# Text attention with scores by key: the shift added by TensorE, exp into transposed probabilities, sums by products with ones

**Trace summary.** One profiled execution on the slowest core, in us unless ns is written; L12 is line 12 of the kernel. 1 busy time (PEld: TensorE's weight loads), 2 busy tenths in 40 slices (PEclk: granted clock), 3 DMA queues, 4 the chain that ended last, 5 costly groups with the idle time before them and its releaser, 6 DMA issues. The chain is left out here.

```text
span 533.8 us, 9990 instructions; the slowest of 8 cores (528.6 to 533.8 us)
## 1 busy us (share of the span) xinstructions
PE 385.5 (72%) x3486; PEld 281.1 (53%) x3486; DVE 402.3 (75%) x1018; ACT 252.4 (47%) x785; POOL 190.3 (36%) x188
## 2 busy tenths in 40 slices
PE   0168568868688688766869868396979787878366
PEld 0168455657565577555757657253645444444142
DVE  3758466888998889978899878836899979883322
ACT  1210236856878367775687737136323622330011
POOL 3407003431267312473124731202665446552100
PEclk9997987899988797998997879658986999897555
DMA  7988149321060320292202040000000000000001
GB/s 113 175 190 212 30 106 265 84 70 26 8 164 2 65 49 12 78 209 48 76 3 77 1 130 22 0 2 0 2 1 0 1 1 1 0 2 0 0 1 38
DMA packets 18433, 30.23 MB, mean 57 GB/s; under 512 B 3300, under 2 KB 12107, under 8 KB 18384
## 3 DMA queue, kind: packets, MB, share of 16 engines
q1 hardware_dynamic: 18192, 29.20, 22.9%
q0 software_dynamic: 192, 0.39, 1.1%
HBM read 28.97 MB, written 0.50 MB: 55 GB/s over the span
## 5 line engine op out<-in xcount | busy, mean ns | idle before, releaser
L899 POOL TENSOR_TENSOR probs<-probs,den 128x384 f32<-128x384 f32 x64 | 57.3, 916 | 77.6 <-DVE den L733 77.6
L1869 POOL TENSOR_TENSOR y<-y,cstate 128x328 f32<-128x328 f32 x48 | 56.9, 1185 | 75.5 <-DVE cstate L1806 74.9
L545 ACT ACTIVATE probs<-txt_bank,neg_max 128x128 f32<-128x128 f32 x192 | 68.0, 375 | 6.4 <-PE txt_bank L371 6.2
L1603 ACT ACTIVATE decay<-dt,a_neg 128x326 f32<-128x326 f32 x48 | 27.0, 566 | 71.8 <-DVE state L1798 71.8
L1395 PE MATMUL bank<-u,wC 128*128 128x328 f16 (+1 forms) x240 | 46.3, 328 | 17.9 <-DVE cstate L1806 17.9
L1395 PE MATMUL bank<-u,wB 128*128 128x328 f16 (+1 forms) x240 | 47.1, 332 | 2.8 <-DVE inp L1786 2.8
L1798 DVE TENSOR_TENSOR_SCAN state<-decay,inp 128x328 f32<-128x328 f32 x48 | 42.2, 880 | 0.6 <-ACT decay L1603 0.4
L739 DVE COPY pT<-txt_bank 128x384 f32<-128x384 f32 x64 | 32.9, 550 | 12.4 <-PE txt_bank L371 12.1
L1395 PEld LDWEIGHTS bank<-u,wC 128*128 128x128 f16 (+1 forms) x240 | 23.2, 104 | 36.2 <-DVE cstate L1806 25.4
L545 ACT ACTIVATION_READ_ACCUMULATOR probs<-txt_bank,neg_max 128x1 f32 x192 | 41.1, 214 | 0.0
L381 PE MATMUL txt_bank<-pT,v_sb 128*32 128x128 f32 x384 | 22.2, 297 | 20.4 <-DVE pT L739 20.4
(11 more groups left out here) (273 smaller groups left out, 924.4 us busy)
## 6 DMA issues: line engine op xcount, KB each, us to landing
tok_w<-in_tok_w SPq DMA_DIRECT2D x5, 729.0 KB
w_qkv_raw<-in_wqkv SPq DMA_DIRECT2D x12, 240.0 KB
w_raw<-in_w SPq DMA_DIRECT2D x12, 192.0 KB
w_raw<-in_w SPq DMA_DIRECT2D x4, 576.0 KB
stage<-in_wB SPq DMA_DIRECT2D x12, 192.0 KB
stage<-in_wC SPq DMA_DIRECT2D x12, 192.0 KB
w_qkv_raw<-in_wqkv SPq DMA_DIRECT2D x4, 480.0 KB
w_raw<-in_w SPq DMA_DIRECT2D x4, 384.0 KB
```

Source lines behind the costliest of these rows:

```text
L545: last = nc.scalar.activation(probs[:, r, i, :], bank[r][:, i * S:(i + 1) * S], ACT.Exp, bias=neg_max[:, r, i:i + 1], accum_out=sums[:, r, ...
L899: nc.gpsimd.tensor_tensor(probs[:, r], probs[:, r], den[:, 1, r].unsqueeze(2).to_broadcast([P, 3, S]), ALU.mult).then_inc(s_norm, 1)
L1603: nc.scalar.activation(decay[:, n % 2, :, 1:], dt[:, j, segment(n)].rearrange("p (s t) -> p s t", s=2)[:, :, 1:], ACT.Exp, scale=a_neg[:, ...
L1869: nc.gpsimd.tensor_tensor(total, total, cstate[:, n % 2, :], ALU.add).then_inc(s_acc, 1)
```

**Starting point.**

| | before |
|---|---|
| median of 3 runs | 536.56 us |
| lowest | 536.48 us |
| the profiled execution | 535.64 us |
| its span, slowest core | 533.8 us |
| spans of all cores | 528.6 to 533.8 us |
| mean granted clock of TensorE, die 0 and die 1 | 0.849 and 0.858 |
| busy: TensorE, VectorE, ScalarE, GpSimd | 385.5, 402.3, 252.4, 190.3 us |

**Reference program.**

```
for l in range(L):
    q, k, v = heads(h @ Wq[l] + bq[l]), heads(h @ Wk[l] + bk[l]), heads(h @ Wv[l] + bv[l])
    scores = where(allowed, q @ k.T / sqrt(16), -1e9)      # band of +-64, mask, padding
    a = softmax(scores) @ v
    h = layer_norm(h + a @ Wo[l] + bo[l], ln1_s[l], ln1_b[l])
    f = gelu(h @ W1[l] + b1[l])
    h = layer_norm(h + f @ W2[l] + b2[l], ln2_s[l], ln2_b[l])
```

**Patch.** Queries stay on the partitions only for the maxima, which now come from scores made of the high part of k alone. GpSimd adds the key bias and the negative maximum into a bf16 tile, `shift`; TensorE transposes it by a product into PSUM and adds k and q upon it, so that scores lie by key with the shift in them. ScalarE does one exp of 128 x 768 straight into the transposed probabilities. TensorE multiplies these with v and, into the other half of the same bank, with ones, so that the denominators come spread over the rows of the output; the padding keys are added by a product with a row. ScalarE makes the reciprocal as exp(-ln), and VectorE normalises the output of 96 x 256 as it leaves PSUM. Rows with no key are handled by a q of zeros (`valid`). Beside it, x is transposed in 32 bits and split after the transposition, v is copied by ScalarE, k and q have two buffers, the FFN's two products use two sets of banks in turn, GpSimd adds the bias of the second FFN product to h, weight preparation of the next layer stands later in VectorE's order, and the tables of ScalarE are loaded by hand. The diff, cut to its core:

```diff
+        def ffn1_banks(w):
+            return (bank[5][:], bank[0][:, 0:256]) if w % 2 == 0 else (bank[1], bank[2][:, 0:256])
+        def ffn2_out(w):
+            return bank[3 if w % B == 1 else 6][:, 0:D]
...
+                def x_transposed(n, u):
+                    if n:
+                        pe.wait_ge(s_xl, n)
+                    nc.tensor.transpose(bank[7][:, 0:S], H[:, u, 0:P], ident[:])
+                    nc.tensor.transpose(bank[7][0:D1, S:2 * S], H[:, u, P:D], ident[:]).then_inc(s_xT, 1)
...
                 def scores(g):
...
                     for r0 in (0, 2):
+                        if g:
+                            pe.wait_ge(s_exp, 2 * (g - 1) + r0 // 2 + 1)
                         for r in (r0, r0 + 1):
-                            if g:
-                                pe.wait_ge(s_exp, 4 * (g - 1) + r + 1)
                             nc.tensor.matmul(bank[r][:, 0:3 * S].rearrange("p (i s) -> p i s", i=3), ident_bf[:],
                                              key_bias[:, u:u + 1, :].to_broadcast([P, 3, S]), start=True, stop=True)
                         for i in range(3):
-                            for part in range(2):
-                                for r in (r0, r0 + 1):
-                                    at = slice(32 * ROW_GROUP[r], 32 * ROW_GROUP[r] + 32)
-                                    last = nc.tensor.matmul(bank[r][:, i * S:(i + 1) * S], q16[at, i, :], k16[at, part, i, :],
-                                                            start=False, stop=(part == 1), skip_group_check=True)
+                            for r in (r0, r0 + 1):
+                                at = slice(32 * ROW_GROUP[r], 32 * ROW_GROUP[r] + 32)
+                                last = nc.tensor.matmul(bank[r][:, i * S:(i + 1) * S], q16[at, g % 2, i, :], k16[at, g % 2, 0, i, :],
+                                                        start=False, stop=True, skip_group_check=True)
                         last.then_inc(s_sc, 1)
...
+                def scores_by_key(g, r0):
+                    pe.wait_ge(s_ke, g + 1)
+                    pe.wait_ge(s_qv, g + 1)
+                    pe.wait_ge(s_shift, 4 * g + r0 + 2)
                     for i in range(3):
-                        last = nc.tensor.transpose(bank[6 + r % 2][:, i * S:(i + 1) * S], probs[:, r, i, :], ident[:])
-                    last.then_inc(s_pTp, 1)
...
+                        for r in (r0, r0 + 1):
+                            nc.tensor.matmul(bank[r][:, i * S:(i + 1) * S], shift[:, r, i, :], ident_bf[:], start=True, stop=True)
+                        for part in range(2):
+                            for r in (r0, r0 + 1):
+                                at = slice(32 * ROW_GROUP[r], 32 * ROW_GROUP[r] + 32)
+                                last = nc.tensor.matmul(bank[r][:, i * S:(i + 1) * S], k16[at, g % 2, part, i, :], q_valid[at, g % 2, i, :],
+                                                        start=False, stop=(part == 1), skip_group_check=True)
+                    last.then_inc(s_scT, 1)
...
+                def outputs(g):
+                    u = g % B
+                    pe.wait_ge(s_qh, g + 1)
+                    if g:
+                        pe.wait_ge(s_oTe, g)
+                    if g and u == 0:
+                        pe.wait_ge(f_c, g)
+                    nc.tensor.matmul(bank[6][0:OD, :].rearrange("p (a t s) -> p a t s", a=2, t=2), ones_row[:], pad_row[:, 0:2 + u:1 + u].unsqueeze(2).to_broadcast([1, 2, 2, S]), start=True, stop=True)
+                    for half in range(2):
+                        pe.wait_ge(s_exp, 2 * g + half + 1)
+                        for odd in range(2):
+                            for den in range(2):
+                                for c, pair in enumerate(PAIR_TILES[half]):
+                                    r = next(r for r in range(4) if 2 * pair + odd in HEADS_OF_GROUP[r])
+                                    i = HEADS_OF_GROUP[r].index(2 * pair + odd)
+                                    at = slice(DH * odd, DH * odd + 2 * DH)
+                                    out = bank[6][32 * c:32 * (c + 1), (2 * den + half) * S:(2 * den + half + 1) * S]
+                                    last = nc.tensor.matmul(out, ones_v[:, at] if den else v_sb[:, g % 2, pair, at], probsT[:, r, i, :],
+                                                            start=False, stop=(odd == 1), skip_group_check=True)
                     last.then_inc(s_pv, 1)
...
                     if l:
                         ffn2(g - 1)
                     attn_x_transposed(g + 2)
+                    scores_by_key(g, 0)
+                    scores_by_key(g, 2)
                     for u in range(B):
-                        attention_unit(g + u)
+                        if u + 1 < B:
+                            scores(g + u + 1)
+                        else:
+                            ffn_x_transposed(g + 1)
+                        outputs(g + u)
+                        if u + 2 < B:
+                            project_kv(g + u + 2)
+                        elif u + 1 < B:
+                            ffn_x_transposed(g)
+                        if u + 1 < B:
+                            scores_by_key(g + u + 1, 0)
+                        if u + 2 < B:
+                            project_q(g + u + 2)
+                        elif u + 1 < B:
+                            ffn1(g, (0, 4))
+                        else:
+                            ffn1(g, (4, NF))
+                            ffn1(g + 1)
+                        if u + 3 < B:
+                            attn_x_transposed(g + u + 3)
+                        if u + 1 < B:
+                            scores_by_key(g + u + 1, 2)
+                        project_o(g + u)
                     ffn_x_transposed(g + 2)
-                    project_o(g + LAST)
...
+                def x_high(n):
+                    act.wait_ge(s_xT, n + 1)
+                    if n >= 2:
+                        wait_last_reader(n - 2)
+                    nc.scalar.copy(xT16[:, n % 2, 0, :], bank[7][:, 0:S])
+                    nc.scalar.copy(xT16[0:D1, n % 2, 2:4, :],
+                                   bank[7][0:D1, S:2 * S].unsqueeze(1).to_broadcast([D1, 2, S])).then_inc(s_xh, 1)
...
+                def probabilities(g, r0):
+                    act.wait_ge(s_scT, 2 * g + r0 // 2 + 1)
                     if g:
...
+                        act.wait_ge(s_pv, g)
+                    nc.scalar.activation(probsT[:, r0:r0 + 2].rearrange("p r i s -> p r (i s)"), score[:, r0:r0 + 2, 0:3 * S],
+                                         ACT.Exp).then_inc(s_exp, 1)
...
+                def denominators(g):
+                    act.wait_ge(s_pv, g + 1)
                     if g:
...
-                def probabilities(g, r):
-                    if g:
-                        act.wait_ge(s_pTp, 4 * (g - 1) + r + 1)
-                    for i in range(3):
-                        last = nc.scalar.activation(probs[:, r, i, :], bank[r][:, i * S:(i + 1) * S], ACT.Exp,
-                                                    bias=neg_max[:, r, i:i + 1], accum_out=sums[:, r, i:i + 1])
-                    last.then_inc(s_exp, 1)
...
+                        act.wait_ge(s_oTe, g)
+                    nc.scalar.activation(r_den[:].rearrange("p t s -> p (t s)"), bank[6][0:OD, 2 * S:4 * S], ACT.Ln).then_inc(s_rd, 1)
+                    act.wait_ge(s_rd, 2 * g + 1)
+                    nc.scalar.activation(r_den[:], r_den[:], ACT.Exp, scale=-1.0).then_inc(s_rd, 1)
...
+                    load_table(nc, EXP_AND_LN)
+                    probabilities(g, 0)
+                    probabilities(g, 2)
...
+                    for u in range(B - 1):
+                        denominators(g + u)
+                        if u + 2 < B:
+                            high_kv(g + u + 2)
+                        else:
+                            x_high(ffn_nth(g))
+                        probabilities(g + u + 1, 0)
+                        if u + 2 < B:
+                            high_qv(g + u + 2)
+                        if u + 3 < B:
+                            x_high(attn_nth(g + u + 3))
+                        probabilities(g + u + 1, 2)
+                        if u == 1 and l + 1 < L:
+                            weights.attn_high(act, l + 1)
+                        if u == 2 and l:
+                            ssm_weights.make_high(act, 2 * l - 2)
+                    x_high(ffn_nth(g + 1))
+                    denominators(g + LAST)
+                    load_table(nc, GELU_SET)
...
+                def x_low(n):
+                    dve.wait_ge(s_xh, n + 1)
+                    nc.vector.tensor_tensor(xT16[:, n % 2, 1, :], bank[7][:, 0:S], xT16[:, n % 2, 0, :], ALU.subtract)
+                    nc.vector.tensor_tensor(xT16[D1:P, n % 2, 2, :], bank[7][0:D1, S:2 * S], xT16[0:D1, n % 2, 3, :],
```

(189 more changed lines are left out.)

431 lines of the change are left out of this document (146 added, 285 removed).

**Effect.** Slower: a run takes 4.9% more time than it did.

| | before | after |
|---|---|---|
| median | 537.09 us (10 runs) | 563.64 us (10 runs) |
| ratio to before | | 1.0489, 95% interval 1.0462 to 1.0516 |
| span of the slowest core, profiled execution | 533.8 us | 562.8 us |
| last FFN norm of layer 0, 1, 2, 3 starts at | 148.4, 216.1, 282.1, 338.5 us | 145.9, 223.3, 302.0, 370.6 us |

The kernel became 4.9% slower. The fourth line is read from VectorE's timeline (the last write of H in each layer). Layer 0 ends 2.5 us earlier than before; layers 1, 2 and 3 take 77.4, 78.7 and 68.6 us where they took 67.8, 66.0 and 56.4. After the text encoder nothing is lost: 192 us remain after it, where 195 us remained.

The account below looks back on a forecast made before the run. VectorE paced the text stretch (215.56 of 250 us); TensorE, at some 213 us after about +17, would become the limit. At 92% busy the stretch loses 18 us; taking about 17 gave 519.5 us, range 503 to 534.

Parts of the forecast that it names:

- the stalls at a layer's end: Text stretch: stalls where VectorE prepared weights ahead of copies were to go, letting TensorE be denser than VectorE was.
- 92% busy: TensorE's forecast busy share in the text stretch, giving about 232 us, 18 us less; at 86% it would be 248 us.
- TensorE's sum: Net change of TensorE's work in the text stretch: about +17 us on 195.84, to some 213 us.
- The shift products and the scores by key: Added TensorE work in attention: 192 shift products of 128 columns, +18.0 us, and scores by key, +18.8 us.
- The padding rows: TensorE's products for padding keys, counted within the sum of about +17 us without a size of their own.
- The first scores: TensorE's scores for the maxima lose their second part, forecast to save 9.4 us.
- the value products and products with ones: In attention on TensorE, products with ones were to double the value products, adding 22.2 us.
- the transposes of x: On TensorE, two transposes of x instead of five products, counted within the +17 us without a size of their own.
- the limit that was forecast: In the text stretch TensorE, at some 213 us, was to replace VectorE, falling to about 155 us, as the limit.
- keep its load: GpSimd in the text stretch: 64 shifts of the shape of the 64 normalisations (57.3 us) leave its load unchanged.
- The strongest way to a slower time: In attention, five engines pass work on the same banks and TensorE idles; about 550 us; any slower result had 0.12.
- a round through five engines: Scores, maxima, GpSimd shift, second scores, exp on the same banks; 2 us more in each of 16 units if slow.

**Why the prediction was wrong.**

The forecast was 519.5 us, 17 us faster; the change measured 563.64 us against 537.09, a ratio of 1.0489 (1.0462 to 1.0516).

**Main cause.** The change was made slower by where it left other work in the in-order queues: new waits for late transfers and weight preparation took the place of the waits that it removed. TensorE's idle time in the text encoder stayed at 60 us (59.7 before, 59.8 after) while its busy time rose by 31.9 us. A part of that rise comes of the waits too, since TensorE started again at the lower clock behind them (granted clock 0.50 after waits of 4.04 and 8.08 us). Four moves of such work, with the new attention itself untouched, took 35.7 us off: from 563.64 to 527.91 us, a ratio to before of 0.9828 (0.9738 to 0.9918). On the slowest core TensorE's idle time fell by 18.2 us with them and its busy time by 16.8.

**Step that failed: that the stalls at a layer's end go and TensorE can be denser than VectorE was, 92% busy.** It was 80% busy (236.2 of 296 us; 77% before). The density was argued from bank pairs and interleaving, with no look at what stands ahead of each new critical instruction in its queue. Four such instructions were overlooked.
- GpSimd now makes the shift without which no second score can start, and weight pieces for the state-space layer stand between the shifts of one unit and those of the next. It waited 8.9 and 7.8 us for their transfers in layers 2 and 3 (2.5 and 0.9 us before), because VectorE now frees the staging buffer, and so starts the transfer, only after GpSimd has come to the piece. With these pieces one unit later alone the kernel took 548.75 us, 14.9 us less.
- The output projection follows its own unit, not the next one, so layer 1 reached it before its row weights had landed (5.7 us). With these transfers queued earlier alone the kernel took 555.80 us, 7.8 us less; with both moves 540.87 us.
- VectorE's weight preparation at a layer's end no longer holds up copies, but holds up the low parts of the first GELU, for which TensorE waited 14.7 us in all (18.1 with both moves, 8.5 once this work was spread). In layer 1 the product behind the wait took 3.04 us, not the 1.65 us that it takes at full clock. With the preparation spread, on top of both moves, the kernel took 533.65 us.
- ScalarE's wait of 6.3 us for the next layer's QKV weights came to light once the others were out of the way. With that transfer queued earlier too, the kernel took 527.91 us.

**TensorE's sum was put at +17 us and came to +31.9.** The shift products and the scores by key were sized at 18.0 and 18.8 us, 36.8 in all. Their intervals overlap, and their union is 46.9 us; at full clock the two together cost some 41 us: 96 groups of two shifts and four scores, one every 0.43 us. The padding rows took 7.2 us and had no size of their own. The first scores gave back 6.7 us, not 9.4. The other way, the value products and products with ones take 36.6 us together, 14.4 more than the value products of before, where 22.2 was forecast, and the transposes of x fell from 15.3 to 12.7 us. The rest of the excess is largely the lower clock after waits: once the waits were cut, TensorE's busy time on the slowest core stood 15 us over before, at a granted clock of 0.92 (0.86 in the change as it was), and on the median core 4 us over, at 0.97 (0.90 before). Scaled to the clock of before, the median core's 210.6 us would be some 227, about 20 more (an estimate). So the forecast of +17 was near for the work, by terms that missed in both directions.

**TensorE is not the limit that was forecast.** On top of the first two moves, leaving out the products with ones brought no gain (546.06 us against 540.87): TensorE was busy 7.8 us less in the text encoder and idle 9.4 us more.

**What held.** VectorE fell from 227 to 173 us (forecast: from 216 to about 155), ScalarE from 182 to 142 us. GpSimd did not keep its load, as was said: it rose from 98.8 to 129.3 us, since the new bias sum (21.9 us) and the masking of q (15.7 us) were left out of the sum. The strongest way to a slower time, about 550 us, pointed the right way and had GpSimd's shift in it, but by another cause: a round through five engines was said to take 2 us more in each unit, while the loss that the four moves took away lay in a few waits of 4 to 9 us. Layer 0, which has no state-space weights, ended 2.5 us earlier than before.

**Open.** After the four moves TensorE still idles 41.6 us, of which 9.8 us are waits for shifts and 7.7 us one wait for an FFN residual, behind ScalarE's wait for a state-space transfer. What the round of scores, maxima, shift, second scores and exp takes from each unit was not measured by itself. The four moves were not run on the kernel before, where GpSimd waited 2.5 and 0.9 us for its pieces and TensorE not at all for row weights.

**What to carry to other kernels.**

When a change makes another engine's instruction critical, read what stands ahead of that instruction in the engine's order, when the transfers land that this work waits for, and which engine frees the buffer that they fill; busy shares do not show it (GpSimd was 44% busy in the stretch). A unit that consumes its weights earlier needs its transfers queued earlier too. A gain that has been swapped for new waits shows in the idle time of the engine that should be the limit: if it has not fallen, look at which releasers have changed.

**What the runs showed of the hardware.**

Removing work from TensorE need not shorten its busy time in proportion. Without the products with ones core 0 executed 356 matmul records fewer between 75 and 340 us (3044 to 2688), yet its busy time fell by only 10.9 us while the granted clock went from 0.90 to 0.88, and the kernel did not become faster. The kernel that leaves them out also began its text encoder 4.4 us later on that core, so the window does not hold quite the same work.

TensorE's clock has two levels, 1.2 and 2.4 GHz. It ran at the lower one (granted clock 0.50) from 197.70 to 200.75 us, after a wait of 4.04 us, and from 247.57 to 253 us, after one of 8.08 us; from 190 to 193.65 us, and from 203 us on for 3 us, it was granted in full. The sum of idle time does not tell the mean: the kernel before idled 59.7 us at 0.90, the change 59.8 us at 0.86, the kernel with the four moves 41.6 us at 0.92. The Trainium skill, TensorE: Matmul & The Clock Gate, section HAM oscillation — how this bites in real kernels, describes matmuls that run at the lower clock after a wait for a transfer; the 3.04 us behind a wait of 4.04 us agrees with it, though that wait was for VectorE and not for a transfer.
